# Switch stage of a four-stage kernel: expert weights stationary and brought per tile, results scattered to token order in the tile loop

**Trace summary.** The page is one execution under the profiler, slowest core; times in us unless marked ns, Lnnn a source line. Parts: engine busy times, 40 slices in busy tenths (PEclk is TensorE's granted clock), DMA queues, the critical chain, the costliest instruction groups (busy, mean ns, idle before and its releaser), DMA issues. The chain is left out here.

```text
span 1123.1 us, 12813 instructions
## 1 busy us (share of the span) xinstructions
PE 762.3 (68%) x3866; PEld 480.6 (43%) x3867; DVE 676.0 (60%) x1368; ACT 361.3 (32%) x633; POOL 561.2 (50%) x488
## 2 busy tenths in 40 slices
PE   4578887387104998888827297467676772889994
PEld 2234444153004898878827132122222231445552
DVE  4577776668981222222217866999999968412235
ACT  3345566224001332222200138343434420223331
POOL 3965522313105677767731401899999934320024
PEclk9779999769556999989878596699999996789998
DMA  2768593150002576666507144134534203411112
GB/s 56 148 141 163 108 258 160 41 188 1 19 1 55 215 229 238 215 198 212 206 18 300 35 67 73 37 103 101 115 103 102 56 1 123 175 34 35 37 33 64
DMA packets 64925, 125.41 MB, mean 112 GB/s; under 512 B 13202, under 2 KB 39100, under 8 KB 62438
## 3 DMA queue, kind: packets, MB, share of 16 engines
q1 hardware_dynamic: 55862, 111.41, 34.1%
q0 software_dynamic: 7424, 13.32, 4.8%
q10 hardware_dynamic: 1584, 0.01, 0.1%
HBM read 99.64 MB, written 26.99 MB: 113 GB/s over the span
## 5 line engine op out<-in xcount | busy, mean ns | idle before, releaser
L1767 PE MATMUL m_acc<-m_hc,identity 128*128 128x512 f32 x256 | 126.8, 619 | 64.9 <-DVE m_hc L1642 63.2
L1472 POOL TENSOR_TENSOR m_dbu<-m_du,m_bs 128x1024 f32<-128x1024 f32 x64 | 151.6, 2395 | 3.4 <-DVE m_h L1631 3.4
L1631 DVE TENSOR_TENSOR_SCAN m_h<-m_da,m_dbu 128x1024 f32<-128x1024 f32 x64 | 144.2, 2271 | 1.6 <-ACT m_da L1543 1.6
L1091 DVE TENSOR_TENSOR e_a<-e_px,e_silu 128x480 f32<-128x480 f32 x64 | 42.1, 657 | 150.9 <-ACT e_silu L1056 150.9
L1543 ACT ACTIVATE m_da<-m_delta,m_nega 128x510 f32<-128x510 f32 x128 | 83.0, 680 | 118.0 <-DVE m_h L1631 109.7
L451 DVE TENSOR_REDUCE a_mx<-a_s 128x2 f32<-128x512 f32 x128 | 84.0, 688 | 43.4 <-PE a_s L551 42.4
L1767 PEld LDWEIGHTS m_acc<-m_hc,identity 128*128 128x128 f32 x256 | 45.9, 192 | 137.3 <-DVE m_hc L1642 96.0
L1027 POOL DMA_INDIRECT pick_results<-e_out,e_idx_out x80 | 79.5, 994 | 43.2 <-issue 23.7
L414 ACT ACTIVATE a_pt<-a_s 128x512 f32<-128x512 f32 x128 | 74.1, 599 | 64.2 <-PE a_s L563 62.9
L1015 POOL DMA_INDIRECT e_g<-expert_rows,e_idx_in x80 | 77.1, 964 | 32.8 <-issue 19.5
L1056 ACT ACTIVATE e_silu<-e_px 128x480 f32<-128x480 f32 x64 | 36.5, 570 | 133.0 <-PE e_px L1145 133.0
(11 more groups left out here) (357 smaller groups left out, 1529.6 us busy)
## 6 DMA issues: line engine op xcount, KB each, us to landing
w<-in_w1T_dram SPq DMA_DIRECT2D x16, 1536.0 KB
m_bs<-state_inputs SPq DMA_DIRECT2D x16, 1024.0 KB, 8.3
w<-in_w2T_dram SPq DMA_DIRECT2D x16, 768.0 KB
pick_results<-a_zero SPq DMA_DIRECT2D x16, 512.0 KB, 7.1
c_z<-pick_results SPq DMA_DIRECT2D x16, 512.0 KB, 10.0
a_bounce<-a_part SPq DMA_DIRECT2D x8, 768.0 KB, 6.3
m_cs<-state_inputs SPq DMA_DIRECT2D x16, 256.0 KB, 3.3
s_ug<-in_ug_dram SPq DMA_DIRECT2D x1, 3584.0 KB
```

Of the source, the lines that this page charges most:

```text
L1472: pool.tensor_tensor(dBu[m % SRING][:], du[:, :, c * CH:(c + 1) * CH], row, ALU.mult).then_inc(dBu_ready, 1)
L1631: v.tensor_tensor_scan(hst[m % SRING][:].rearrange("p h t -> p (h t)"), dA[m % 2][:].rearrange("p h b t -> p (h b t)"), dBu[m % SRING][:]. ...
L1767: x = pe.matmul(acc[h][:], ident[:], hC[m % HRING][:, h, :], start=False, stop=(n == DS - 1))
```

**Timings so far.**

| what | us |
|---|---|
| median of three runs | 1121.84 |
| the profiled execution, its own time | 1124.79 |
| its span in the trace | 1123.1 |
| busy: TensorE, VectorE, GpSimd, ScalarE | 762.3, 676.0, 561.2, 361.3 |
| switch stage, first to last instruction, about | 944 to 1123 |
| first gate product of the tile loop starts | 996.78 |
| mean granted TensorE clock | 0.864 of full speed |

**Reference program.**

```python
def _L1_ffn_ref(x, router_w, up_w, gate_w, down_w, shared_up_w, shared_gate_w, shared_down_w):
    logits = jnp.einsum('bsd,de->bse', x, router_w)          # 8 classes
    probs = jax.nn.softmax(logits, axis=-1)
    topk_vals, topk_idx = jax.lax.top_k(probs, 2)
    top1_val, top1_idx = topk_vals[..., 0], topk_idx[..., 0]
    hid = jnp.einsum('bsd,edh->ebsh', x, up_w) * jax.nn.silu(jnp.einsum('bsd,edh->ebsh', x, gate_w))
    # 7 experts, up and gate 128 x 512, down 512 x 128; class 7 has no expert
    mask = (top1_idx[None, :, :] == jnp.arange(7)[:, None, None]).astype(x.dtype)
    routed = jnp.einsum('ebsh,ehd,ebs->bsd', hid, down_w, mask)
    shid = (x @ shared_up_w) * jax.nn.silu(x @ shared_gate_w)
    return 2.0 * top1_val[..., None] * routed + shid @ shared_down_w

x = x + _layernorm(_L1_ffn_ref(_layernorm(x), ...))
```

**Modification.**

- The weights of one tile's expert (up, gate and down side by side, 768 KB) are brought by a DMA per tile into one of four buffers; UG and DW are no longer loaded.
- The weights are the stationary operand of gate and up and the turned tokens move, 128 wide, so the hidden values come out turned. The four transposes and their copy are gone. The router's gate value multiplies the result and not the hidden values.
- Each tile's result is scattered by an indirect DMA to token order in `ys`, with the token's number carried in the sorted row; `ys` is filled with zeros ahead. The 16 gathers become four plain loads.
- The tile count is 22 and the loops are written out on all engines. There are six row buffers, three result buffers and two banks for the down product.
- Three shared chunks are done ahead of the tile loop and one after it; the shared down product comes out in token order, so it needs no turning back.
- The class is found from the logits and not from the probabilities. The last normalisation is applied by ScalarE, with its shift from GpSimd.

```diff
-XW = E + 4
-TILES = NT + NR
+XW = E + 2
+TILES = (TOK + NR * (P - 1)) // P
+XS, YS, WS = 6, 3, 4
+WROW = 2 * RH + RT * E
...
-        UG = sb("ug", [P, NR, 2, RH])
-        DW = sb("dw", [P, NR, RT, E])
-        zero = sb("zero", [P, TILES * XW])
+        W = [sb(f"w{i}", [P, WROW]) for i in range(WS)]
+        zero = sb("zero", [P, TILES, XW])
+        none = sb("none", [P, 2 * E])
...
-            sp.dma_start(UG[:], io["ug"]).then_inc(routed_loaded, 16)
-            sp.dma_start(DW[:], io["dw"]).then_inc(routed_loaded, 16)
-            sp.wait_ge(zero_ready, 1)
-            sp.dma_start(xs.rearrange("(p r) c -> p (r c)", p=P), zero[:]).then_inc(cleared, 16)
+            sp.wait_ge(zero_ready, 2)
+            sp.dma_start(xs.rearrange("(p r) c -> p (r c)", p=P), zero[:].rearrange("p r c -> p (r c)")
+                         ).then_inc(cleared, 16)
+            sp.dma_start(ys.rearrange("(p q r) c -> p q (r c)", p=P, r=2),
+                         none[:].unsqueeze(1).to_broadcast([P, NT // 2, 2 * E])).then_inc(blank, 16)
...
+            def load_weights(j):
+                e = sp.value_load(eid[0:1, j:j + 1], min_val=0, max_val=NR - 1)
+                if j >= WS:
+                    sp.wait_ge(y_psum, j - WS + 1)
+                sp.dma_start(W[j % WS][:], io["wts"][bass.ds(e, 1)].rearrange("a p c -> (a p) c")
+                             ).then_inc(w_in[j % WS], 16)
+            def load_rows(j):
+                if j >= XS:
+                    sp.wait_ge(y_out[(j - XS) % YS], uses(j - XS, YS))
+                sp.dma_start(xt[j % XS][:], src[j]).then_inc(x_in[j % XS], 16)
+            sp.wait_ge(eid_ready, 1)
+            for j in range(WS):
+                load_weights(j)
             sp.wait_ge(sorted_, 16 * NT)
...
+            for j in range(XS):
+                load_rows(j)
+            for j in range(WS, TILES):
+                if j + XS - WS < TILES:
+                    load_rows(j + XS - WS)
+                load_weights(j)
+            for i in range(YS):
+                sp.wait_ge(y_out[i], 16 * len(range(i, TILES, YS)))
+            tokens = ys.rearrange("(t p) e -> p t e", p=P)
+            for c in range(NCH):
+                sp.dma_start(back[:, chunk(c)], tokens[:, chunk(c)]).then_inc(returned[c], 16)
...
-            pool.wait_ge(y_out[0], 16 * ((TILES + 1) // 2))
-            pool.wait_ge(y_out[1], 16 * (TILES // 2))
-            pool.wait_ge(zrow_out, 16)
-            for t in range(NT):
-                pool.indirect_dma_start(back[:, t, :], None, ys, bass.IndirectOffsetOnAxis(ap=pos[:, t:t + 1], axis=0)
-                                        ).then_inc(returned[t // TPC], 16)
-            norms.roots(pool, step, 1)
...
+            pool.wait_ge(blank, 16)
+            for j in range(TILES):
+                pool.wait_ge(y_ready, j + 1)
+                row = xt[j % XS][:].bitcast(I32)[:, E + 1:E + 2]
+                pool.indirect_dma_start(ys, bass.IndirectOffsetOnAxis(ap=row, axis=0), yt[j % YS][:], None,
+                                        bounds_check=TOK - 1, oob_is_err=False).then_inc(y_out[j % YS], 16)
+            for c in range(NCH):
+                at = chunk(c)
+                pool.wait_ge(norms.stats_ready, NCH + c + 1)
+                step.then(pool.tensor_scalar(norms.var_eps[:, 1, at], norms.mean_var[:, 1, at, 1], 1.0, EPS,
+                                             ALU.mult, ALU.add))
+                step.then(pool.tensor_tensor(norms.rstd[:, 1, at], norms.var_eps[:, 1, at], norms.half[:], ALU.pow))
+                step.then(pool.tensor_tensor(shift[:, at], norms.mean_var[:, 1, at, 0], norms.rstd[:, 1, at], ALU.mult))
+                pool.tensor_scalar(shift[:, at], shift[:, at], -1.0, None, ALU.mult).then_inc(shift_ready, 1)
...
+            for c in range(NCH):
+                act.wait_ge(shift_ready, c + 1)
+                for t in range(c * TPC, (c + 1) * TPC):
+                    a = act.activation(Y[:, t, :], Y[:, t, :], ACT.Identity, bias=shift[:, t:t + 1],
+                                       scale=norms.rstd[:, 1, t:t + 1])
+                a.then_inc(scaled, 1)
...
+            shared(2)
+            def gate(j):
                 dve.wait_ge(silu_ready, j + 1)
-                dve.wait_ge(x_in[s4], 16 * (k4 + 1))
-                if not (isinstance(j, int) and j < 2):
-                    dve.wait_ge(hT2_psum, j - 1)
-                v.scalar_tensor_tensor(hid[s][:], pu[s][:], xt[s4][:, E:E + 1], gl[s][:], ALU.mult, ALU.mult
-                                       ).then_inc(hid_ready, 1)
+                if j >= 2:
+                    dve.wait_ge(y_psum, j - 1)
+                v.tensor_tensor(hidT[j % 2][:].rearrange("p a b -> p (a b)"), gl[j % 2][:], pu[j % 2][:], ALU.mult
+                                ).then_inc(hid_ready, 1)
+            def result(j):
                 dve.wait_ge(y_psum, j + 1)
...
+                dve.wait_ge(x_in[j % XS], uses(j, XS))
+                if j >= YS:
+                    dve.wait_ge(y_out[j % YS], uses(j - YS, YS))
+                v.tensor_scalar(yt[j % YS][:], py[j % 2], xt[j % XS][:, E:E + 1], None, ALU.mult).then_inc(y_ready, 1)
+            gate(0)
+            for j in range(1, TILES):
+                gate(j)
+                result(j - 1)
+            result(TILES - 1)
+            shared(3)
...
             def add_up(c):
...
+                dve.wait_ge(returned[c], 16)
+                if c < NCH - 1:
+                    dve.wait_ge(sd_read, c + 1)
+                    step.then(v.tensor_tensor(Y[:, chunk(c)], Y[:, chunk(c)], back[:, chunk(c)], ALU.add))
+                else:
+                    dve.wait_ge(sd_psum, c + 1)
+                    step.then(v.tensor_tensor(Y[:, chunk(c)], pr_[:].rearrange("p (t e) -> p t e", e=E),
+                                              back[:, chunk(c)], ALU.add))
...
+            def residual(c):
+                dve.wait_ge(scaled, c + 1)
+                v.tensor_tensor(X[:, chunk(c)], X[:, chunk(c)], Y[:, chunk(c)], ALU.add).then_inc(final_ready, 1)
...
-                for j in range(RT):
-                    m = pe.matmul(pr_[:], sd[:, j, :], sact[:, c % 2, j, :], start=(j == 0), stop=(j == RT - 1))
+                for t in range(TPC):
+                    for j in range(RT):
+                        m = pe.matmul(pr_[:, t * E:(t + 1) * E], sact[:, c % 2, j, t * P:(t + 1) * P], sd[:, j, :],
+                                      start=(j == 0), stop=(j == RT - 1))
                 m.then_inc(sd_psum, 1)
...
             shared_up(1, range(RT // 2, RT))
+            shared_up(2, range(RT // 2))
             shared_down(1)
...
+            shared_up(2, range(RT // 2, RT))
+            shared_down(2)
...
+            def up(j):
+                s = j % 2
+                pe.wait_ge(w_in[j % WS], uses(j, WS))
                 pe.wait_ge(xT_ready, j + 1)
+                if j >= 2:
                     pe.wait_ge(hid_ready, j - 1)
+                for g, bank in ((1, pg[s]), (0, pu[s])):
+                    for i in range(RT):
+                        m = pe.matmul(bank[:, i * P:(i + 1) * P], W[j % WS][:, g * RH + i * P:g * RH + (i + 1) * P],
+                                      xT[s][:], start=True, stop=True)
+                m.then_inc(ug_psum, 1)
+            def down(j):
+                s = j % 2
                 pe.wait_ge(hid_ready, j + 1)
+                if j >= 2:
+                    pe.wait_ge(y_ready, j - 1)
                 for i in range(RT):
+                    m = pe.matmul(py[s], hidT[s][:, i, :], W[j % WS][:, 2 * RH + i * E:2 * RH + (i + 1) * E],
                                   start=(i == 0), stop=(i == RT - 1))
                 m.then_inc(y_psum, 1)
...
+            turn(0)
+            turn(1)
+            pe.wait_ge(sh_gated, 3 * RT)
+            up(0)
+            for j in range(TILES):
+                if j + 2 < TILES:
+                    turn(j + 2)
+                if j + 1 < TILES:
+                    up(j + 1)
+                else:
+                    pe.wait_ge(hid_ready, TILES - 1)
+                    shared_up(3, [0])
+                down(j)
             pe.wait_ge(hid_ready, TILES)
...
+            shared_up(3, range(1, RT))
             shared_down(3)
```

**Effect.** Change in run time: +0.64%.

The changed kernel takes 1129.61 us (median of 8 runs, 1124.8 to 1131.36) where the kernel before takes 1121.71 (8 runs, 1118.16 to 1125.11). The ratio is 1.0064, 95% interval 1.0039 to 1.0088: slower by 0.6%, and 28 us above the forecast. The profiled execution spans 1128.5 us.

The account below looks back on a forecast made before the run. TensorE was to wait for weights behind the scatter and row load, 3.8 us a tile. From 1121.8 us, loop -8, tail -13 and start +1 gave 1102 us, range 1088 to 1116.

Parts of the forecast that it names:

- The mechanism: Tile loop: the sync queue's row load ahead of tile j's weights waits until tile j-4 is scattered, so TensorE waits for weights.
- the size of its round: Tile loop: 8.7 us from copy to weights plus 2.7 us of up and down products span three tiles, 3.8 us each.
- the loop: Tile loop: first four tiles, their weights already there, save 4 us and one tile less saves 4, together -8 us.
- The products' term: Tile loop, on TensorE: the up part of tile j and down part of j-1 take 2.7 us of a round.
- The transfers' terms: Tile loop: scatter landing 2.3 us; sync issues, register load and the 768 KB weights, the weights estimated at 3.9 us.
- strongest way to a slower kernel: Tile loop: weights and scatters disturb each other on DMA engines, 5.0 us a tile, 1123 or 1126 us; chance of slower 0.05.
- TensorE's need of 2.8 us a tile: Tile loop: with weights stationary and the transposes, their copy and register work gone, TensorE needs about 2.8 us a tile.
- The tail: After the loop: adding up starts 8 us after the last result, not 24; normalisation gives back 3; sum -13 us.
- The start: Ahead of the loop: a third quarter of the shared work is added while rows are sorted, taken as +1 us.
- an idle TensorE: Ahead of the loop: TensorE stands idle while rows are sorted, so a third quarter of the shared work fills it.

**Why the prediction was wrong.**

The main cause of the slowdown is a wait on the sync engine's queue, which issues its loads in order. Each tile's 768 KB weight load is issued behind a row load, and that row load waits until the scatter of an earlier tile's results has landed, so scatter, weights and products run one after another. With the same queue order and the same bytes, but 12 row buffers in place of 6, so that the row load never waits, the tile loop fell from 100.3 to 63.2 us and the kernel from 1129.6 to 1093.65 us.

- **The mechanism was seen; the step that failed is the size of its round.** The prediction described this chain, down product, scatter, row load, weights, up and down products, three tiles to a round. It gave it 11.4 us, 3.8 us a tile. In the changed kernel's chain of waits the six rounds from one down product's end (1006.98) to that of three tiles on, the last at 1094.56, took 14.6 us each in the mean, 4.9 us a tile, where the kernel before needed 3.85. Forecast and mean of the six rounds: weights from issue to the first product on them 3.9 and 4.6; scatter landing 2.3 and 3.3; up and down products 2.7 and 4.2; copy and issues 2.5 and 2.5. The excess of 3.2 us a round makes 19 us over 18 tiles, of the 20 us by which the loop missed (forecast -8, measured +12).
- **The products' term.** The up part of one tile and the down part of another were sized at the full clock, 2.7 us. After TensorE had waited 3.8 us for weights, eight gate instructions took 2.08 us where they take 0.89, and the granted clock of 1012 to 1027 us was 0.77 of full speed (the two levels are 1.2 and 2.4 GHz). The Trainium skill, page "TensorE: Matmul & The Clock Gate", section "Part 1: The HAM clock gate (the "warmup" mystery)", says that the default state is throttled and activity releases the throttle. The trace agrees with that rule. The lowered clock was gone together with the wait (1.00 in the whole loop with 12 row buffers), and it is not what makes the loop wait. With the weight load issued ahead of the row load, the granted clock was 0.96 from 1002 to 1084 us and the loop still took 84.2 us, 21 more than the 63.2 without the wait. With products added in the waits, the granted clock was 1.00 in 1012 to 1027 us and the kernel took 1131.0 us.
- **The transfers' terms.** The weights were extrapolated from loads of 64 and 256 KB, which gave 3.9 us; on the chain they took 4.3 to 4.8. The scatter was taken from one of the kernel before, in a stretch where the DMA engines were busy 0.16 of the time: 2.3 us. Beside weight loads it took up to 5.1 us on the chain and 6.5 off it; with no weight loads in the loop, all 22 scatters landed in 2.1 to 2.9 us. The Trainium skill's page "DMA: Bandwidth & Descriptors", section "Queues, rings and completion order", says that each DMA engine takes its queues in turn, a packet at a time. The longer landings fit it, though no run here shows the turns themselves. A penalty for sharing was in the prediction only as its strongest way to a slower kernel (a tile at 5.0 us, 1123 us, or 1126 with a lowered clock), which had been given 5 in 100. That way came near in its number, at 4.9 us a tile and 1129.6, but only in part in its terms: it had weights at 6.5 us and the scatter at 3.3, the chain showed 4.6 and 3.3, and the products on a lowered clock made up the rest.
- **TensorE's need of 2.8 us a tile was right**, with the weights stationary and eight 128-wide instructions in 0.89 us. Once nothing waits, it is 2.79 us.
- **The tail was right**: forecast -13 us, measured 38.1 to 25.9, -12.2. One scatter and four plain loads take the place of 16 gathers.
- **The start was wrong**: forecast +1, measured +7.7. The prediction let a third quarter of the shared expert fill "an idle TensorE" while rows are sorted, and named no row that shows it idle. That work is 10.5 us (four gate and up pairs at 1.72 and a down part of 3.6). Before, TensorE was already busy 19.4 of the 23 us from 972 to 995. With the chunk put back behind the loop, the loop began 50.3 us after the stage's start in place of 60.2, but the tail grew to 36.3 us and the kernel took 1133.3 us. About 3 of the 7.7 us belong to that one execution: its shared products between 968 and 974 us ran at a granted clock of 0.50, while in the execution with 12 row buffers they ran at 1.00 and the loop began after 57.4 us. It began after 57.4 to 57.7 us in the three others with the chunk ahead of the loop, too.

Together: tail -12, loop +12, start +8, so +8 in all. With the wait in the queue removed, the loop alone gave -25.

What stays open is what each of the three terms would give back by itself, since the chain moves when one of them shrinks: in the kernel with added products it ran over the scatters of other tiles, of 4.3 to 5.2 us in place of 2.2 to 5.1, and the loop stayed as long.

**What to carry to other kernels.**

When loads for different buffers share one in-order queue, follow each wait in it to what it holds back behind it: a small load that waits for a slow store stops the large load behind it, though that one's own buffer is free. Moving the wait behind the load shifts the coupling by one tile (84.2 us of loop); enough buffers that it never waits remove it (63.2 us). And where a chain of unloaded latencies comes out near an engine's own pace, size it again with its transfers in flight together and with the clock after a wait: here all three of these terms erred to the same side.

**What the runs showed of the hardware.**

- The landing of a 64 KB scatter moved from 2.24 us to 5.06 on the chain of the changed kernel and to 6.32 with the two loads swapped, beside 768 KB loads on another queue; with no such loads in the loop it stayed at 2.1 to 2.9.
- Weights stationary and 128 columns moving cost TensorE hardly more than 512 columns moving: 0.89 us for eight instructions against 0.86 for two, for the same product at the full clock.
- 768 KB loads landed in a median of 4.6 us while the loop moved 257 GB/s; a stream of them at one every 2.8 us kept TensorE busy 63.00 of 63 us.
